# The first rope unit moves one stage ahead, the third one into the first head, and the broadcast of the feed-forward scales is cut in five

## The chip, the cores and the metric

The kernel runs on the eight cores of one Trainium2 chip, which are numbered 0 to 7; cores 0 to 3 lie on one die and 4 to 7 on the other. The time is that of the slowest core, in device microseconds (us). Before the change the median of three runs is 532.88 us (532.42 to 533.64).

## The reference, cut to what matters

The program is a small language-model tower of two layers over sequences of 512 tokens of width 512. What the change touches is the attention of the first layer and the weights of the feed-forward block behind it:

```python
# L0 attention: 16 heads, D_NOPE 128, D_ROPE 64, Q_LORA 384, KV_LORA 128
q = rmsnorm(hidden_states @ wq_a.T, q_norm_w) @ wq_b.T
q_nope, q_pe = (q[..., :D_NOPE], q[..., D_NOPE:])
q_pe = apply_rope(q_pe, cos, sin)            # x * c + rot * s
k_pe = apply_rope(k_pe[:, :, None, :], cos, sin)
scores = jnp.einsum('bqhd,bkhd->bhqk', qf, kf) * SCALE      # causal
attn = jnp.einsum('bhqk,bkhd->bqhd', softmax(scores), v)
# L0 feed-forward: both weights are quantised to 8 bits by row
scale = jnp.maximum(jnp.max(jnp.abs(w), axis=-1, keepdims=True) / 127.0, EPS)
wq = jnp.clip(jnp.round(w / scale), -127.0, 127.0) * scale
```

The feed-forward weights are w_gate_up (2816 x 512) and w_down (512 x 1408). Their row scales are 2816 + 512 = 3328 numbers.

## The kernel before, in words

Each sequence is shared by two cores. The program runs in stages with a barrier of all engines between them: **e** (embedding, layer norm, the latents of queries and keys, and products of weights that make one 384-row query weight per head; 0 to 91 us), **a** (attention of the first layer, head after head; 91 to 344 us), **f** (the quantised feed-forward block), and then attention and feed-forward of the second layer. Inside a stage each of the engines PE, ACT, DVE, POOL and SP runs an instruction list that is written out by hand; they meet in semaphores only. SP issues the transfers, all of them into one queue, and a wait in its list holds up every transfer behind it.

**Rope units.** The position part of the queries is made for two heads and 256 tokens at a time; unit j is pair j//2 of heads and half j%2 of the tokens. A unit is nine matmuls on PE (`query_rope`, L1229 to L1231, PS<-OPS,WRH and WRL), then on DVE one product with the cosines (L1062, QPC), four with the sines (L1065, QPF) and a sum (L1068), on ACT the high part (L1164, QPS), and on DVE the low part twice (`rope_low`, L1074, QPS). All matmuls work on numbers split into a high and a low part. It needs the table TRIG (512 KB, loaded at L325 in stage e) and the pair's weights WRH and WRL, which POOL splits (L301, L303). Three units are made ahead of the loop over heads (0 and 1 at the start of stage a, 2 at the start of head 0), after which each head h below 13 makes unit h + 3.

**A head** on PE: `scores` in four row tiles (L1229 to L1231, L1274 to L1276), the turning of the probabilities (`turn`, L1285, L1288), the latent query of the head after (`query_latent`, nine matmuls of 512 columns on WH and WL), the rope unit, the values and the output product. DVE takes the row maxima of the scores (L1081, NMX), reciprocals of sums (L1087, RSUM) and the low parts PTL (L1095), QNL (L1053) and OTL (L1103). ACT takes exponentials and high parts. POOL multiplies each probability tile by 1/sum (`normalise`, L1031, PR; three tiles in a row and then the fourth), and splits the next query weight into WH and WL (L290, L292) when SP's load of it (WQ, L278) has landed.

**Feed-forward weights beside the heads.** They pass through a ring FW of three buffers. In heads 0 to 5 DVE takes row maxima, five pieces a head (L828, FAM); head 6 makes the scales and sends them to DRAM (`scale_scr`). From head 7 on POOL multiplies three pieces a head by the scales of their columns (`weight_mul`, L856, FW<-FW,SW), behind the fourth tile of `normalise` and ahead of the query weight's split. DVE rounds each piece in the head after (L861), at three places; the first 16 pieces are 128x704 of w1 (their scales are columns 704c to 704c+703 of SW with c = piece mod 4), the last 11 are 128x512 of w2 (columns 2816 to 3327). SW is the row of 3328 scales repeated on all 128 partitions, 1664 KB. It arrives in one transfer at head 8 of SP's list (L819), and again with the other scales (for stage f) at its end (L823).

SP's list runs a head ahead: `weight_sync(h)` first loads the pieces that POOL multiplies in head h - 1 (each waits for a buffer, which DVE's rounding sets free), then three pieces for the sums of the second feed-forward block (L789, WVO, absolute sums on ACT at L795), then what there is of scales. Ahead of it in the list stand WQ(h) and at even h the rope weights WR (L282).

## Time and profile before

| what | value |
|---|---|
| median of three runs | 532.88 us (532.42 to 533.64) |
| the profiled execution's own time | 531.6 us |
| its span on core 4, the slowest | 529.8 us |
| spans of cores 0 to 7 | 516.2, 520.7, 527.0, 525.3, 529.8, 527.2, 520.4, 523.6 us |
| mean granted TensorE clock, cores 0 to 7 | 0.974, 0.967, 0.963, 0.958, 0.920, 0.928, 0.969, 0.973 |
| busy in the span of core 4 | PE 88%, PEld 65%, DVE 70%, ACT 48%, POOL 37% |
| chain of waits that ended last | PE 49%, DVE 24%, ACT 11%, DMA 6%, POOL 3% |
| SW<-scale_scr | 2 transfers of 1664.0 KB, median 9.2 us from issue to landing |

A row of the timeline reads: start in us, duration in us, engine, line, operation, written tile <- read tiles, shape, count of like instructions in a row; in brackets the idle time of that engine ahead of the row and what ended it. SPq is SP's queue of transfers: its rows are issues and not the time that data moves. The granted clock is a share of full speed: 1.00 is TensorE's upper level (2.4 GHz), 0.50 its lower one (1.2 GHz), and a value between them is a mean over a stretch with both.

### The profile page before, as it was taken

How to read it: one execution, taken by the hardware profiler on the slowest of the kernel's cores; microseconds unless marked ns; L12 is line 12 of the kernel's file. 1: busy time of each engine (PE TensorE's matmuls, PEld its weight loads, DVE VectorE, ACT ScalarE, POOL GpSimd, SP SyncE). 2: the span in 40 equal slices, each digit the busy share in tenths (PEclk: the TensorE clock that was granted, in tenths of full speed). 3: DMA queues.
4: the chain of work that ended last, by engine and by line, in shares of the span. 5: the costliest groups of instructions: out<-in, count | busy, mean ns of one | idle time of the engine just before them, and what ended most of it. 6: DMA issues, size and time to landing. Idle time of an engine off the chain costs nothing.

```text
span 529.8 us, 7908 instructions; the slowest of 8 cores (516.2 to 529.8 us)
## 1 busy us (share of the span) xinstructions
PE 468.8 (88%) x2740; PEld 341.9 (65%) x2740; DVE 369.3 (70%) x787; ACT 256.6 (48%) x582; POOL 194.9 (37%) x252
## 2 busy tenths in 40 slices
...
GB/s 216 274 183 57 150 244 127 76 110 114 128 110 140 164 149 217 98 172 144 117 109 148 115 136 100 169 241 116 0 0 1 1 1 159 160 163 38 0 1 40
DMA packets 36406, 62.10 MB, mean 117 GB/s; under 512 B 3984, under 2 KB 17296, under 8 KB 36112
## 3 DMA queue, kind: packets, MB, share of 16 engines
...
## 4 chain that ended last, share of the span: by engine, by line
PE 49%; DVE 24%; ACT 11%; DMA 6%; issue 3%; POOL 3%; SPq 2%; PEldq 1%; POOLq 0%; ACTq 0%; PEld 0%; DVEq 0%
PE PS L1229 6%; PE PS L1231 5%; PE PS L1230 5%; DVE QPF L1065 4%; DVE QPS L1074 4%; PE PS L2089 4%; PE PS L624 3%; PE PS L650 3%; DVE NMX L1081 3%; DMA wqk_scr<-WQKE 3%; PE PS L1556 3%; ACT PR L1183 2%; PE PS L1755 2%; PE PS L1781 2%; PE PS L1756 2%
## 5 line engine op out<-in xcount | busy, mean ns | idle before, releaser
L1031 POOL TENSOR_SCALAR PR<-PR,RSUM 128x128 f32<-128x128 f32 (+1 forms) x64 | 35.0, 555 | 92.7 <-DVE RSUM L1087 92.5
L1183 ACT ACTIVATE PR<-PS,NMX 128x128 f32<-128x128 f32 (+1 forms) x64 | 33.5, 526 | 55.8 <-DVE NMX L1081 55.6
L856 POOL TENSOR_TENSOR FW<-FW,SW 128x704 f32<-128x704 f32 (+1 forms) x27 | 44.6, 1678 | 5.4 <-DMA SW<-scale_scr 4.8
L1229 PE MATMUL PS<-OPS,QNH 128*128 128x128 f32 (+1 forms) x64 | 26.6, 415 | 13.6 <-ACT PR L1183 9.4
L1172 ACT ACTIVATE PTH<-PS 128x256 fp32r<-128x256 f32 (+2 forms) x48 | 23.5, 490 | 27.5 <-PE PS L1288 27.5
L948 POOL TENSOR_SCALAR GW<-GW,WSC 128x1024 f32<-128x1024 f32 x16 | 18.6, 1164 | 46.6 <-DMA GW<-in_c_fc 28.3
L1095 DVE TENSOR_TENSOR PTL<-PS,PTH 128x256 fp32r<-128x256 f32 (+2 forms) x48 | 26.5, 552 | 8.6 <-ACT PTH L1172 8.1
L2089 PE MATMUL PS<-VB,PT 128*128 128x33 f32 x256 | 30.1, 273 | 0.8 <-DVE RS L1936 0.8
L2089 PEld LDWEIGHTS PS<-VB,PT 128*128 128x128 f32 x256 | 29.8, 192 | 1.3 <-issue 1.2
L1081 DVE TENSOR_REDUCE NMX<-PS 128x1 f32<-128x128 f32 (+1 forms) x64 | 29.3, 478 | 0.6 <-PE PS L1276 0.5
L1229 PE MATMUL PS<-VOH,OTH 128*128 128x512 f32 x64 | 27.1, 424 | 1.6 <-DVE OTL L1103 1.6
L1065 DVE TENSOR_TENSOR QPF<-PS,TRIG 32x256 f32<-32x256 f32 x64 | 26.9, 420 | 2.0
L795 ACT ACTIVATE WVO<-WVO 128x512 f32<-128x512 f32 x32 | 20.0, 626 | 16.4 <-DMA WVO<-in_c_projT 8.3
L609 PE MATMUL PS<-WKV,WQN 128*128 128x128 f32 x96 | 15.3, 299 | 13.9 <-DMA WOT<-in_woT 9.1
L1231 PE MATMUL PS<-VOH,OTL 128*128 128x512 f32 x64 | 26.5, 414 | 0.0
L1288 PE MATMUL PS<-CST,PR 128*128 128x128 f32 x144 | 25.5, 289 | 1.1 <-DVE PTL L1095 0.9
L1230 PE MATMUL PS<-VOL,OTH 128*128 128x512 f32 x64 | 26.4, 412 | 0.0
L1229 PE MATMUL PS<-PTH,OPS 128*128 128x256 f32 (+1 forms) x66 | 22.5, 341 | 3.6 <-DVE PTL L1095 3.6
L1087 DVE RECIPROCAL RSUM<-SUM 128x1 f32<-128x1 f32 x64 | 8.8, 156 | 23.4 <-ACT PR L1183 23.2
L624 PE MATMUL PS<-MSK,TAB 128*32 128x512 bf16 x384 | 23.8, 386 | 0.9 <-DVE MSK L497 0.9
L609 PEld LDWEIGHTS PS<-WKV,WQN 128*128 128x128 f32 x96 | 12.9, 205 | 17.4 <-DMA WOT<-in_woT 9.1
L1229 PE MATMUL PS<-OPS,WH 128*128 128x512 f32 x48 | 22.0, 457 | 2.1 <-DVE OTL L1103 2.1
...
## 6 DMA issues: line engine op xcount, KB each, us to landing
...
FW<-in_w1T SPq DMA_DIRECT2D x16, 352.0 KB, 3.4
...
SW<-scale_scr SPq DMA_DIRECT2D x2, 1664.0 KB, 9.2
```

The source lines that it names most:

```text
L609: mm = eng.matmul(PS[:, QK_BANK, k * P:(k + 1) * P], WQN[:, u, k * P:(k + 1) * P], WKV[:, u, 0, :], start=True, stop=True)
L624: mm = eng.matmul(PS[32 * r:32 * r + 32, n % 2, :], TAB[:, part, q, :], MSK[:, q, r * S:(r + 1) * S], start=(q == 0 and part == 0), stop=( ...
L856: eng.tensor_tensor(w, w, piece_rows(i)[0], ALU.mult).then_inc(fw_mul, 1)
L1031: eng.tensor_scalar(PR[:, i, 0:(i + 1) * P], PR[:, i, 0:(i + 1) * P], RSUM[:, u, i:i + 1], 1.0, ALU.mult, ALU.mult).then_inc(pn_ready, 1)
L1065: eng.tensor_tensor(QPF[other:other + ROPE // 2, :], rope_psum(j)[r:r + ROPE // 2, :], TRIG[r:r + ROPE // 2, 1, q], ALU.mult).then_inc(qp_ ...
L1081: eng.tensor_reduce(NMX[:, u, i:i + 1], PS[:, bank, col:col + (i + 1) * P], AX, ALU.max, negate=True)\
L1095: eng.tensor_tensor(PTL[:, 0:i + 1, i * P:(i + 1) * P], PS[:, PTB, col:col + (i + 1) * P].rearrange("p (k q) -> p k q", q=P), PTH[:, 0:i + ...
L1183: eng.activation(PR[:, i, 0:(i + 1) * P], PS[:, bank, col:col + (i + 1) * P], ACT.Exp, bias=NMX[:, u, i:i + 1], accum_out=SUM[:, u, i:i + ...
L1229: eng.matmul(out, lhs[0], rhs[0], start=start, stop=False, skip_group_check=skip)
L1230: eng.matmul(out, lhs[0], rhs[1], start=False, stop=False, skip_group_check=skip)
L1231: return eng.matmul(out, lhs[1], rhs[0], start=False, stop=stop, skip_group_check=skip)
L2089: mm = eng.matmul(PS[:, 6 + m % 2, r * (HD + 1):(r + 1) * (HD + 1)], PT1[:, m % 3, r, c * P:(c + 1) * P], VB[:, c, hp, :], start=(c == 0), ...
```

## The change

Three things change. (1) Unit 0 of the rope moves into stage e, on PE behind `weights(10)`, on DVE around `low(2)`, on ACT behind `weights(12)`; so that it can, the load of TRIG is issued earlier, SP's wait on it goes, and POOL splits the first rope weights ahead of `rms(2)`. (2) In stage a DVE starts with `query_low(0, 0)` and unit 1; unit 2's matmuls stay near the start on PE, while on DVE unit 2 moves from the start of head 0 to behind `query_low(1)`. (3) SW is filled by five transfers, one for each group of columns, each with its own semaphore: four of 128x704 (352 KB) and one of 128x512 (256 KB). Of the first filling three are issued where the one was, and two a head later; of the second, two are issued at h = 14, two at h = 15 and one at the end.

```diff
@@ e_sync @@
                 if h == 6:
                     for p in range(2):
                         rope_weights(eng, p)
+                    eng.dma_start(TRIG[:, :, :], a["consts"][:, C_ROPEQ:].rearrange("p (r n) -> p r n", r=2))\
+                       .then_inc(trig_loaded, 16)
                 if h == 8:
...
-                    eng.dma_start(TRIG[:, :, :], a["consts"][:, C_ROPEQ:].rearrange("p (r n) -> p r n", r=2))\
-                       .then_inc(trig_loaded, 16)
-            eng.wait_ge(trig_loaded, 16)
@@ e_pool @@
             rstd(3)
+            split_rope_weights(eng, 0)
             rms(2)
-            split_rope_weights(eng, 0)
@@ ACT in stage e @@
             weights(12)
+            rope_high(eng, 0)
             squares(3)
@@ DVE in stage e @@
             rope_key(2)
+            eng.wait_ge(trig_loaded, 16)
+            rope(eng, 0)
             low(2)
+            rope_low(eng, 0)
@@ PE in stage e @@
-            weights(10, 11)
+            weights(10)
+            eng.wait_ge(h_ready, NT)
+            eng.wait_ge(lo_ready, 2 * LOS)
+            query_rope(eng, 0)
+            weights(11)
@@ weight_sync @@
+        def scale_rows(eng, row, *chunks):
+
+            for c in chunks:
+                q = slice(c * CUT, min((c + 1) * CUT, ROWS1 + ROWS2))
+                eng.dma_start(SW[:, q], scale_scr[row:row + 1, q].to_broadcast([P, q.stop - q.start])).then_inc(fw_rows[c], 16)
...
             if h == SCALE_AT + 2:
                 eng.wait_ge(fw_scr, 64)
-                eng.dma_start(SW[:, :], scale_scr[1:2].to_broadcast([P, ROWS1 + ROWS2])).then_inc(fw_rows, 16)
+                scale_rows(eng, 1, 0, 1, 2)
+            if h == SCALE_AT + 3:
+                scale_rows(eng, 1, 3, 4)
+            if h == NH - 2:
+
+                eng.wait_ge(fw_mul, KT * 4)
+                scale_rows(eng, 0, 0, 1)
+            if h == NH - 1:
+                scale_rows(eng, 0, 2, 3)
             if h == NH:
 
                 eng.wait_ge(fw_mul, TURNED)
-                eng.dma_start(SW[:, :], scale_scr[0:1].to_broadcast([P, ROWS1 + ROWS2])).then_inc(fw_rows, 16)
+                scale_rows(eng, 0, 4)
@@ weight_mul @@
-            if i == NATURAL:
-                eng.wait_ge(fw_rows, 16)
+            eng.wait_ge(fw_rows[(i - NATURAL) % 4 if i < NATURAL + KT * 4 else 4], 16)
@@ a_dve @@
-            rope(0)
-            rope_low(0)
             query_low(0, 0)
-            rope(1)
-            rope_low(1)
+            rope(eng, 1)
+            rope_low(eng, 1)
...
-                if h == 0:
-                    rope(2)
...
                 if more:
                     query_low(h + 1, 1 - u)
+                if h == 0:
+                    rope(eng, HALF_AHEAD - 1)
...
                 weight_dve(eng, h, 3)
+                if h == 0:
+                    rope_low(eng, HALF_AHEAD - 1)
```

DVE, from the opening of stage a to the first tile of head 0. QPC and QPF are the products of a rope unit, QPS its low parts, QNL the low part of the latent query, NMX the row maxima of scores. Before:

```order
L1062 TENSOR_TENSOR QPC<-PS,TRIG 128x256 [waits qp_ps,s_open]
L1065 TENSOR_TENSOR QPF<-PS,TRIG 32x256 x4
L1068 TENSOR_TENSOR QPF<-QPF,QPC 128x256 [waits qp_prod]
L1074 TENSOR_TENSOR QPS<-QPF,QPS 64x256 [waits qp_hi]
L1074 TENSOR_TENSOR QPS<-QPF,QPS 64x256
L1053 TENSOR_TENSOR QNL<-PS,QNH 128x512 [waits qn_hi]
L1062 TENSOR_TENSOR QPC<-PS,TRIG 128x256 [waits qp_ready,qp_ps]
L1065 TENSOR_TENSOR QPF<-PS,TRIG 32x256 x4
L1068 TENSOR_TENSOR QPF<-QPF,QPC 128x256 [waits qp_prod]
```

And after it:

```order
L1116 TENSOR_TENSOR QNL<-PS,QNH 128x512 [waits qn_hi,s_open]
L1038 TENSOR_TENSOR QPC<-PS,TRIG 128x256 [waits qp_ready,qp_ps]
L1041 TENSOR_TENSOR QPF<-PS,TRIG 32x256 x4
L1044 TENSOR_TENSOR QPF<-QPF,QPC 128x256 [waits qp_prod]
L1050 TENSOR_TENSOR QPS<-QPF,QPS 64x256 [waits qp_hi]
```

The eight instructions of unit 0 have left the head of this stage.

DVE in the second half of head 0. PTL is the low part of turned probabilities, FAM a row maximum of a weight piece. Before:

```order
L828 TENSOR_REDUCE FAM<-FW 128x1 [waits fw_in2]
L1074 TENSOR_TENSOR QPS<-QPF,QPS 64x256 [waits qp_hi]
L1074 TENSOR_TENSOR QPS<-QPF,QPS 64x256
L1093 TENSOR_TENSOR PTL<-PS,PTH 128x128 [waits pt_hi]
L1095 TENSOR_TENSOR PTL<-PS,PTH 128x2x128
L1053 TENSOR_TENSOR QNL<-PS,QNH 128x512 [waits qn_hi]
L828 TENSOR_REDUCE FAM<-FW 128x1 [waits fw_in0]
L1095 TENSOR_TENSOR PTL<-PS,PTH 128x3x128 [waits pt_hi]
```

And after it:

```order
L849 TENSOR_REDUCE FAM<-FW 128x1 [waits fw_in2]
L1134 TENSOR_TENSOR PTL<-PS,PTH 128x128 [waits pt_hi]
L1136 TENSOR_TENSOR PTL<-PS,PTH 128x2x128
L1116 TENSOR_TENSOR QNL<-PS,QNH 128x512 [waits qn_hi]
L1038 TENSOR_TENSOR QPC<-PS,TRIG 128x256 [waits qp_ready,qp_ps]
L1041 TENSOR_TENSOR QPF<-PS,TRIG 32x256 x4
L1044 TENSOR_TENSOR QPF<-QPF,QPC 128x256 [waits qp_prod]
L849 TENSOR_REDUCE FAM<-FW 128x1 [waits fw_in0]
L1050 TENSOR_TENSOR QPS<-QPF,QPS 64x256 [waits qp_hi]
L1050 TENSOR_TENSOR QPS<-QPF,QPS 64x256
L1136 TENSOR_TENSOR PTL<-PS,PTH 128x3x128 [waits pt_hi]
```

All of unit 2 on DVE now stands between QNL of head 1 and the low part of the third turned tile; before, its products stood ahead of head 0's first FAM row.

SP at h = 8 and h = 9. FW is the ring, WVO the pieces for the sums, SW the scales, WQ the query weights of the head after, WR rope weights. Before:

```order
L760 DMA FW<-in_w1T 128x704 [waits fw_used] x3
L789 DMA WVO<-in_c_fc 128x512 [waits gs_used,vo_ready_pool] x3
L819 DMA SW<-scale_scr 128x3328 [waits fw_scr]
L278 DMA WQ<-wqk_scr 128x384 [waits wl_ready]
L760 DMA FW<-in_w1T 128x704 [waits fw_used] x3
L789 DMA WVO<-in_c_fc 128x512 [waits gs_used,vo_ready_pool] x3
L278 DMA WQ<-wqk_scr 128x384 [waits wl_ready]
L282 DMA WR<-in_wpe 128x3x128 [waits rl_ready]
```

And after it:

```order
L767 DMA FW<-in_w1T 128x704 [waits fw_used] x3
L796 DMA WVO<-in_c_fc 128x512 [waits gs_used,vo_ready_pool] x3
L814 DMA SW<-scale_scr 128x704 [waits fw_scr]
L814 DMA SW<-scale_scr 128x704 x2
L278 DMA WQ<-wqk_scr 128x384 [waits wl_ready]
L767 DMA FW<-in_w1T 128x704 [waits fw_used] x3
L796 DMA WVO<-in_c_fc 128x512 [waits gs_used,vo_ready_pool] x3
L814 DMA SW<-scale_scr 128x704
L814 DMA SW<-scale_scr 128x512
L278 DMA WQ<-wqk_scr 128x384 [waits wl_ready]
L282 DMA WR<-in_wpe 128x3x128 [waits rl_ready]
```

Columns 2112 to 3327 of the scales, which were part of the one transfer, are now two transfers behind three waiting ring loads and three WVO loads, and ahead of the next WQ and WR. In the same way two pieces of 128x704 of the second filling now stand ahead of the WQ loads at h = 15.

## Rows read from the trace of the kernel before

**Rows 1.** Stretches of core 4: busy time (count) by engine, PEclk, DMA share, GB/s.

```profile
102.20:111.60 9.40, 8.15 (x22) 6.19 (x23) 7.60 (x21) 3.63 (x12) 2.08 (x4) 0.50 0.33 90
240.00:344.00 104.00, 98.14 (x496) 82.64 (x496) 75.79 (x168) 53.71 (x147) 64.01 (x71) 0.81 0.45 132
```

**Rows 2.** Timeline of stage e from 72 us: PE.

```profile
76.01 0.91 PE L609 MATMUL PS<-WKV,WQN 128*128 128x128 f32 x6 [1.86 <-ACT WQKE L383]
```

**Rows 3.** Timeline of stage e: DVE.

```profile
78.70 0.29 DVE L545 TENSOR_TENSOR OPS<-PS,OPS 128x128 fp32r<-128x128 f32 x1 [5.67 <-ACT OPS L415]
...
84.16 0.23 DVE L533 TENSOR_TENSOR KR<-PS,CST 128x64 f32<-128x64 f32 x1 [3.30 <-PE PS L651]
```

**Rows 4.** Timeline of stage e: POOL.

```profile
73.14 0.19 POOL L346 TENSOR_SCALAR MSQ<-SSQ 128x2 f32<-128x2 f32 x1 [4.70 <-ACT SQ L399]
```

**Rows 5.** Timeline of stage e: ACT.

```profile
84.16 0.28 ACT L397 ACTIVATE SQ<-PS 128x128 f32<-128x128 f32 x1 [3.30 <-PE PS L651]
```

**Rows 6.** Timeline of the start of stage a: DVE.

```profile
92.58 0.42 DVE L1062 TENSOR_TENSOR QPC<-PS,TRIG 128x256 f32<-128x256 f32 x1 [1.88 <-PE PS L1231]
93.03 1.77 DVE L1065 TENSOR_TENSOR QPF<-PS,TRIG 32x256 f32<-32x256 f32 x4
94.84 0.43 DVE L1068 TENSOR_TENSOR QPF<-QPF,QPC 128x256 f32<-128x256 f32 x1
96.25 0.87 DVE L1074 TENSOR_TENSOR QPS<-QPF,QPS 64x256 fp32r<-64x256 f32 x2 [0.98 <-ACT QPS L1164]
97.16 0.69 DVE L1053 TENSOR_TENSOR QNL<-PS,QNH 128x512 fp32r<-128x512 f32 x1
```

**Rows 7.** Timeline of head 0: PE.

```profile
91.13 0.38 PE L1229 MATMUL PS<-OPS,WRH 128*128 128x256 f32 x1 [1.45 <-SPq L157]
...
102.28 0.69 PE L1229 MATMUL PS<-OPS,QNH 128*128 128x384 f32 x1 [2.76 <-DVE QPS L1074]
```

**Rows 8.** Timeline of heads 7 and 8: SP's issues.

```profile
206.90 0.42 SPq L819 DMA_DIRECT2D SW<-scale_scr  x1
...
225.59 5.18 SPq L760 DMA_DIRECT2D FW<-in_w1T  x3
...
232.25 0.42 SPq L278 DMA_DIRECT2D WQ<-wqk_scr  x1
```

**Rows 9.** Timeline of heads 7 and 8: POOL.

```profile
218.09 5.36 POOL L856 TENSOR_TENSOR FW<-FW,SW 128x704 f32<-128x704 f32 x3 [4.77 <-DMA SW<-scale_scr]
...
230.94 5.48 POOL L856 TENSOR_TENSOR FW<-FW,SW 128x704 f32<-128x704 f32 x3
237.82 0.60 POOL L290 TENSOR_SCALAR WH<-WQ 128x384 fp32r<-128x384 f32 x1 [1.40 <-DMA WQ<-wqk_scr]
...
241.38 1.39 POOL L1031 TENSOR_SCALAR PR<-PR,RSUM 128x128 f32<-128x128 f32 x3
```

**Rows 10.** Timeline of heads 7 and 8: DVE.

```profile
218.41 1.66 DVE L1068 TENSOR_TENSOR QPF<-QPF,QPC 128x256 f32<-128x256 f32 x1
...
220.99 2.74 DVE L1074 TENSOR_TENSOR QPS<-QPF,QPS 64x256 fp32r<-64x256 f32 x2 [0.20 <-ACT QPS L1164]
...
231.62 1.58 DVE L1010 TENSOR_TENSOR VOL<-WVO,VOH 128x512 fp32r<-128x512 f32 x1
```

**Rows 11.** Transfers issued from 225 to 245 us: count, KB each, median us to landing.

```profile
FW<-in_w1T SPq DMA_DIRECT2D x5, 352.0 KB, 3.2
...
WQ<-wqk_scr SPq DMA_DIRECT2D x1, 192.0 KB, 5.5
WR<-in_wpe SPq DMA_DIRECT2D x1, 192.0 KB, 6.5
```

**Rows 12.** Timeline of head 9: PE.

```profile
242.27 0.35 PE L1285 MATMUL PS<-CST,PR 128*128 128x128 f32 x1 [0.25 <-POOL PR L1031]
```

**Rows 13.** Timeline of head 9: ACT.

```profile
251.50 0.63 ACT L795 ACTIVATE WVO<-WVO 128x512 f32<-128x512 f32 x1 [3.75 <-DMA WVO<-in_c_fc]
```

**Rows 14.** Timeline of head 14: POOL.

```profile
313.91 1.42 POOL L1031 TENSOR_SCALAR PR<-PR,RSUM 128x128 f32<-128x128 f32 x3
```

More of the change, by code:

```diff
@@ L1004, in out_count, with split_product, rope, rope_low @@
             return h + 1 + (part or 0)
+        def split_product(eng, out, lhs, rhs, start, stop, skip=False):
+            eng.matmul(out, lhs[0], rhs[0], start=start, stop=False, skip_group_check=skip)
+            eng.matmul(out, lhs[0], rhs[1], start=False, stop=False, skip_group_check=skip)
+            return eng.matmul(out, lhs[1], rhs[0], start=False, stop=stop, skip_group_check=skip)
+        def rope(eng, j):
+            q = slice((j % 2) * HALF, (j % 2 + 1) * HALF)
+            eng.wait_ge(qp_ps, j + 1)
+            if j:
+                eng.wait_ge(qp_ready, 2 * j)
+            eng.tensor_tensor(QPC[:, :], rope_psum(j), TRIG[:, 0, q], ALU.mult).then_inc(qp_prod, 1)
+            for r in range(0, P, ROPE // 2):
+                other = r ^ (ROPE // 2)
+                eng.tensor_tensor(QPF[other:other + ROPE // 2, :], rope_psum(j)[r:r + ROPE // 2, :],
+                                  TRIG[r:r + ROPE // 2, 1, q], ALU.mult).then_inc(qp_prod, 1)
+            eng.wait_ge(qp_prod, ROTATIONS * (j + 1))
+            eng.tensor_tensor(QPF[:, :], QPF[:, :], QPC[:, :], ALU.add).then_inc(qp_sum, 1)
+        def rope_low(eng, j):
+            eng.wait_ge(qp_hi, 2 * j + 2)
+            for e in range(2):
+                eng.tensor_tensor(rope_stack(j, e)[rows_of(1 - e), :], QPF[rows_of(e), :],
+                                  rope_stack(j, e)[rows_of(e), :].bitcast(F32), ALU.subtract).then_inc(qp_ready, 1)
+        def rope_high(eng, j):
+            eng.wait_ge(qp_sum, j + 1)
+            for e in range(2):
+                eng.activation(rope_stack(j, e)[rows_of(e), :], QPF[rows_of(e), :], ACT.Copy).then_inc(qp_hi, 1)
+        def query_rope(eng, j):
+            p, i = divmod(j, 2)
+            q = slice(i * HALF, (i + 1) * HALF)
+            eng.wait_ge(rl_ready, p + 1)
+            for k in range(QK):
+                mm = split_product(eng, rope_psum(j), (WRH[:, p % 2, k, :], WRL[:, p % 2, k, :]),
+                                   (OPS[:, QH + k, q], OPS[:, QLO + k, q]), k == 0, k == QK - 1)
+            mm.then_inc(qp_ps, 1)
         def weights_low(eng, h):
@@ L1158, in query_high @@
                 eng.activation(QNH[:, u, :], PS[:, QB, :], ACT.Copy).then_inc(qn_hi, 1)
-            def rope_high(j):
-                eng.wait_ge(qp_sum, j + 1)
-                for e in range(2):
-                    eng.activation(rope_stack(j, e)[rows_of(e), :], QPF[rows_of(e), :], ACT.Copy).then_inc(qp_hi, 1)
             def turned_high(h, u, i):
@@ L1212, in a_act @@
                 weights_high(h, u)
+                if h == 0:
+                    rope_high(eng, HALF_AHEAD - 1)
                 pieces = head_sums(h)
```

66 lines of the change are left out of this document (16 added, 50 removed).

## The prediction, made before the changed kernel had run

> **What bounds the kernel now.** I read the cores' spans first: core 4 ends last (529.8 us) and core 0 ends 13.6 us earlier with the same work. The page's stretches by engine come next: PE 88% busy, DVE 70%. Averages don't price this change, since it touches the head of stage a and heads 7 to 9 and 14, so the rest is read from timelines of these places. In the first 9.4 us of real work in head 0 the granted clock is 0.50, the lower level, and from 240 to 344 us it is 0.81 on this core [rows 1]. At the opening of stage a PE soon waits for DVE: 2.76 us for the low rope parts [rows 7]. At head 7 POOL waits 4.77 us for the scales, and the multiplications then run beside DVE work that is stretched [rows 9, 10]. At head 9 POOL comes out of its splits straight into `normalise` with no idle time, and PE waits 0.25 us for that [rows 9, 12]: there POOL is on the path, with no slack on core 4.
>
> **Part 1, unit 0 in stage e.** Nothing is removed; nine matmuls, six + two DVE instructions and two on ACT move. PE: nine matmuls fit in under the 1.45 us that lie between PE's opening matmul at 91.13 and DVE's first product at 92.58 [rows 6, 7]; behind `weights(10)` PE idles 1.86 us [rows 2]. DVE: 0.42 + 1.77 + 0.43 = 2.62 us [rows 6] ahead of `low(2)`, which has 5.67 us idle before it, and 0.87 behind it, in 3.30 us of idle [rows 3]. POOL: the split goes ahead of `rms(2)`, into 4.70 us of idle [rows 4]. ACT: two copies in 3.30 us of idle [rows 5]. TRIG's issue moves two weight products up SP's list, behind the first rope weights, so it has landed when DVE wants it. Cost 0. If the cover were gone, PE's matmuls would come 1.2 us late or DVE's 2.6 would; the third tile is on the path of stage e, so the bound is 0 to +2.
>
> **Part 2, the opening of stage a.** Before, DVE's QNL of head 0 stands behind unit 0: it starts at 97.16. Now it is first, and waits for nine matmuls of 512 columns, about twice the opening unit's 256: between 1.45 and 2.9 us from 91.13, I take 2.5, and 0.5 for ACT's high part: 94.1, or 3.0 us earlier. Everything behind it, unit 1, its low part and the first row maxima, is 3.0 earlier. PE's wait of 2.76 ahead of the third score tile [rows 7] ends on the same chain and shrinks by about 1, as PE itself starts 1.2 us of matmuls less.
> Unit 2's work does not go, it moves: 2.62 + 0.87 = 3.5 us of DVE come back in the second half of head 0, between QNL of head 1 and PTL of the third turned tile. It was in head 0 before too, ahead of the first maximum that PE's third tile feeds, so DVE's total in head 0 is the same; but PE now waits these 3.5 us or a little more for that PTL, ahead of its fourth turn. DVE is the busiest there (7.60 of 9.40 us [rows 1], with PE at half its clock). Gain at a like clock: between 1.4 (cold before and after: PE's part at the lower level stays) and 2.9 (warm in both). If the shorter wait keeps the clock up where before it fell, PE's 8.15 us busy at 0.50 would be 4.1, of which DVE's own 7.60 hides most: at best 4.4 in all. I take -2.9, range -1 to -4.4.
>
> The row shows that PE's 2.76 us of waiting stand ahead of a stretch at 0.50 [rows 1, 7]. The Trainium skill, page "TensorE: Matmul & The Clock Gate", section "HAM oscillation — how this bites in real kernels", says that a wait of PE for its next operand lets the clock fall, and that the matmuls behind it start cold. By that rule the sum depends on which waits grow: the one here gets shorter, a new one of some 4 us comes in head 9 (below); the trace agrees at this place.
>
> **Part 3, first filling of SW, head 7.** The one transfer is issued at 206.90 and POOL starts at 218.09 [rows 8, 9], 11.1 us later. Chunk 0 is 352 of 1664 KB and first: it can land some 4 to 5 us sooner (the other 1312 KB no longer stand before its semaphore), near 213.5 to 214. POOL has idled 4.77 us there, since its last tile; nothing of POOL's behind is on the path on core 4. What it brings is on DVE: beside the multiplications the sum takes 1.66 against 0.43, and the low parts 2.74 against 0.87 [rows 6, 10]: 3.1 us. The multiplications now meet other instructions, of which VOL is one that took 1.58 beside them in head 8 against 0.69 for a like QNL [rows 6, 10]: 0.9. Gain 2.2; bounds 0 (the same stretch elsewhere) and 3.1.
>
> The stretched rows are a fact of the trace. "SBUF — State Buffer" of the Trainium skill, section "Who interferes with whom", says that only the port pair shared by GpSimd and VectorE contends, and that it is held for a whole instruction. By it an instruction reading PSUM and SBUF would not be blocked: QPC, the four QPF (1.78) and QNL pass, and the price would move off DVE, 3.1 in place of 2.2.
>
> **Part 4, first filling, head 8.** The price. Chunks 3 and 4 are put behind three ring loads, the third of which waits for DVE's rounding (the group runs 225.59 to 230.77), and behind three WVO loads. So chunk 3 is issued in WQ's place, at 232.25 [rows 8]. It lands like WQ did, 5.5 us (WR, issued behind it, 6.5; the ring's transfers of the same size 3.2) [rows 11]: at 237.8. POOL's first multiplication of head 8 (piece 3, which now waits for chunk 3) started at 230.94 [rows 9], so it is 6.9 late. POOL's 1.40 of waiting for WQ behind it is absorbed (WQ is issued 0.9 later, but POOL later still). So `normalise` of head 9 is 5.5 late, and as it has no idle ahead of it and PE waits for it [rows 9, 12], PE is 5.5 late, one to one. Bounds by landing at 3.2 and 6.5: +3.2 and +6.5. What queues behind POOL's waiting instruction: the splits into WH and WL (the query of head 10), then `normalise`; for both PE waits, then ACT and DVE. SP's next ring loads wait for roundings and move along.
>
> **Part 5, head 9.** ACT waits 3.75 us for a WVO piece there [rows 13], and DVE behind it; this wait is on the loads' side, which don't move with PE, so some comes back: -0.8, bounds -0.3 to -1.6. PE's new idle time is about 5.5 + 0.25 us. With nine + nine + twelve matmuls behind the wait at the lower level PE needs twice the time; in head 0 the 8.15 busy us at 0.50 would be 4.1 [rows 1], a difference of 4, part of it under DVE. Here I take +1.5, bounds 0 to +2.5.
>
> **Part 6, second filling.** At h = 15 704 KB stand ahead of WQ; at the rate of the group (352 KB in 3.2 us [rows 11], of which a part is latency) WQ lands about 1.9 us later. On core 4 `normalise` follows the splits with no idle [rows 14], and PE has a slack of nearly that: +0.5, bounds 0 to +1.9. At the end of the stage only 256 KB are left of 1664; nobody waits for it before either: 0. Eight more DMA issues on SP, 0.42 us each [rows 8], lie in its idle time: 0. Each `weight_mul` waits on its own semaphore: 0.
>
> **Sum.** -2.9 - 2.2 + 5.5 - 0.8 + 1.5 + 0.5 + 0 = +1.6 on the profiled execution's own 531.6 us (span 529.8 and 1.8 around it): 533.2. The median of the runs stands 1.3 above the profiled one, so the forecast is 532.9 + 1.6 = 534.5 us.
>
> **Rivals.** (A) Faster: chunk 3 lands in time. Its place is SP's list at h = 9, its price the landing. If it lands as the ring's transfers do, 3.2 us from issue, head 8 costs 3.2; PE's wait is then near 3, and the clock's 1.5 falls away: -2.9 - 2.2 + 3.2 - 0.3 = -2.2, 530.7 us. With the clock's price gone, it decides at a cost of 5.1 for head 8; with it, at 3.9, that is at a landing 3.9 us from the issue. For it: the same size in 3.2 us; against: in this place of the list the two rows show 5.5 and 6.5. (B) No change: POOL's lateness meets 1 us of slack on the core that then ends last, and the clock costs 1.0 and not 1.5: 1.6 - 1.0 - 0.5 = +0.1, 533.0. For it: core 4 leads the next core by only 2.6 us of span; against: it is core 4's rows that show no slack [rows 9]. (C) Slower by more: the opening gives only 1.4 (cold before and after), head 9's wait costs 2.5 in clock, and head 14 its 1.9: -1.4 - 2.2 + 5.5 - 0.8 + 2.5 + 1.4 = +5.0, 537.9 us. For it: 0.81 over the 104 us from 240 [rows 1] shows how easily core 4 falls; against: the same number means that there is less to lose. (D) The change doesn't do what it says in stage e: the gap of 1.86 us is filled when the query latents aren't ready, `low(2)` comes 1 to 2 late, and all else as in the sum: 536. Or chunks 0 to 2 share the engines and land together, so that head 7 gives 1 in place of 2.2: 535.6.
>
> **Chances.** Forecast 0.42, own range 532.6 to 536.5. (A) 0.25, (B) 0.14, (C) 0.12, (D) 0.07. What a measurement can tell from no change is about 0.2%, 1.1 us. Faster by more: most of (A) and a little of the forecast, 0.29. Within: part of (A), most of (B), the low edge of the forecast, 0.24. Slower: 0.47. Range at 8 in 10: from (A)'s 530.7 less a little to (C), 530.3 to 538.3.
>
> **What would show it.** DVE's first row of stage a is QNL near 94, and head 0 ends 2 to 4 us earlier: part 2 right. The wait of PE behind `weights(10)` shrinks without `low(2)` being later: part 1. First multiplication at head 7 near 214, DVE's sum and low parts short: part 3. POOL's row of three multiplications at head 8 with 5 to 7 us of idle put down to DMA SW, and PE's first turn of head 9 waiting 4 to 6 us for PR: part 4; if that idle is under 4, (A) is right. The granted clock of the stretch behind it tells of part 5, the rows at head 15's `normalise` of part 6. The prediction is wrong if DVE's rounding frees the ring's buffers sooner, so that chunk 3 is issued near the group's start, or if PE was not held by POOL on the core that ends last.

## The result: 1.45% slower

The changed kernel takes 1.0145 times as long as the one before (95% interval 1.0105 to 1.0186, from 20 runs of each). In some executions the cores of one die run longer at a lower clock, and the ratios and medians given here leave those out. On 532.9 us that is +7.7 us, 5.6 to 9.9. The forecast was +1.6 with a range up to 538.3, so its sign was right, and its size and the upper end of its range were wrong. The profiled execution took 540.18 us. Its cores ended at 534.6, 529.8, 537.0, 529.9, 525.5, 529.6, 538.3 and 533.2 us. Core 6 is now the last, and core 4, the last one before, is the first. Which core ends last thus changes from run to run. A mean over the eight cores is steadier: 523.8 us before, 532.2 after, +8.4.

So the table takes, on each core, the start of POOL's first `normalise` row (PR<-PR,RSUM) of every head, and the mean over eight cores of the steps between them. One execution of each kernel stands in it, in us.

| stretch | before | after | difference |
|---|---|---|---|
| start of the kernel to head 0's normalise | 106.9 | 101.3 | -5.6 |
| head 0 | 14.7 | 17.3 | +2.7 |
| heads 1 to 6 | 85.8 | 85.8 | 0 |
| head 7 | 17.0 | 14.8 | -2.2 |
| head 8 | 15.6 | 23.7 | +8.1 |
| head 9 | 14.6 | 14.7 | +0.1 |
| heads 10 to 12 | 44.5 | 44.9 | +0.3 |
| head 13 | 12.5 | 16.7 | +4.3 |
| head 14 | 11.6 | 11.8 | +0.2 |
| from head 15's normalise to the end | 200.5 | 201.1 | +0.6 |

The differences are taken before rounding. Four places carry it: the opening, and heads 7, 8 and 13. I read them on core 4, on which the rows of before stand. The first is the opening of stage a on DVE (start, duration, engine, line, tiles; idle time before it and what ended it in brackets):

```profile
95.33 0.69 DVE L1116 TENSOR_TENSOR QNL<-PS,QNH 128x512 fp32r<-128x512 f32 x1 [3.58 <-ACT QNH L1197]
...
99.54 0.87 DVE L1050 TENSOR_TENSOR QPS<-QPF,QPS 64x256 fp32r<-64x256 f32 x2 [0.92 <-ACT QPS L1057]
100.44 0.62 DVE L1122 TENSOR_REDUCE NMX<-PS 128x1 f32<-128x128 f32 x2
```

and on PE of the same core:

```profile
92.19 0.50 PE L1027 MATMUL PS<-OPS,WH 128*128 128x512 f32 x1 [1.45 <-SPq L157]
...
100.46 0.44 PE L1027 MATMUL PS<-OPS,QNH 128*128 128x384 f32 x1 [1.64 <-DVE QPS L1050]
...
113.33 1.09 PE L1304 MATMUL PS<-CST,PR 128*128 128x128 f32 x4 [4.53 <-DVE PTL L1136]
```

QNL stands 3.14 us behind PE's opening matmul (95.33 to 92.19); before it was 6.03 (97.16 to 91.13 [rows 6, 7]). That is 2.9 us gained, as forecast. PE's wait for the low rope parts fell from 2.76 [rows 7] to 1.64, and a new one of 4.53 us stands ahead of the last turn, where unit 2 now sits on DVE. The stretches of the same core (busy time and count by engine, granted clock, DMA share, GB/s) show the clock ahead of that wait and around it:

```profile
100.00:109.40 9.40, 6.99 (x36) 5.16 (x36) 7.53 (x20) 3.92 (x12) 4.11 (x7) 1.00 0.46 127
...
109.00:118.00 9.00, 4.67 (x21) 4.51 (x21) 8.30 (x18) 2.75 (x6) 2.70 (x4) 0.62 0.16 45
```

On this core the stretch of slow clock has moved from ahead of the last turn to around it (before: 0.50 from 102.2 to 111.6 [rows 1]). Nothing was lost ahead of it: PE's first matmul of stage a starts at 91.0 us on the mean of the cores, before and after. From there to the end of head 0 it is 30.6 us before and 27.7 after.

Unit 0 in stage e stands on DVE as forecast, in the gap ahead of `low(2)`:

```profile
76.37 0.42 DVE L1038 TENSOR_TENSOR QPC<-PS,TRIG 128x256 f32<-128x256 f32 x1 [2.29 <-PE PS L1029]
...
79.75 0.29 DVE L545 TENSOR_TENSOR OPS<-PS,OPS 128x128 fp32r<-128x128 f32 x1 [0.69 <-ACT OPS L414]
```

0.69 us of idle time are left of 5.67 [rows 3], so `low(2)` still waits for ACT and not for the rope.

SP's issues at h = 9, on core 4:

```profile
224.91 1.33 SPq L796 DMA_DIRECT2D WVO<-in_c_fc  x3
226.28 1.51 SPq L814 DMA_DIRECT2D SW<-scale_scr  x2
227.85 0.59 SPq L278 DMA_DIRECT2D WQ<-wqk_scr  x1
```

POOL in heads 7 and 8:

```profile
210.56 5.48 POOL L876 TENSOR_TENSOR FW<-FW,SW 128x704 f32<-128x704 f32 x3 [0.80 <-DMA SW<-scale_scr]
...
234.85 5.25 POOL L876 TENSOR_TENSOR FW<-FW,SW 128x704 f32<-128x704 f32 x3 [9.84 <-DMA SW<-scale_scr]
240.08 0.50 POOL L290 TENSOR_SCALAR WH<-WQ 128x384 fp32r<-128x384 f32 x1
...
243.47 1.65 POOL L1094 TENSOR_SCALAR PR<-PR,RSUM 128x128 f32<-128x128 f32 x3
```

At head 7 POOL waits 0.80 us and not 4.77 [rows 9]. DVE at that place, first VOL before the change (alone), then VOL and the low parts of the rope after it (beside the multiplications):

```profile
214.60 0.68 DVE L1010 TENSOR_TENSOR VOL<-TOK,VOH 128x512 fp32r<-128x512 f32 x1
```

```profile
211.04 1.77 DVE L1073 TENSOR_TENSOR VOL<-TOK,VOH 128x512 fp32r<-128x512 f32 x1
...
217.24 1.27 DVE L1050 TENSOR_TENSOR QPS<-QPF,QPS 64x256 fp32r<-64x256 f32 x2 [0.20 <-ACT QPS L1057]
```

At head 8 it waits 9.84 us, where before it had no wait, and PE then waits for it:

```profile
244.61 0.48 PE L1301 MATMUL PS<-CST,PR 128*128 128x128 f32 x1 [6.15 <-POOL PR L1094]
```

In the transfers issued from 226 to 228 us (count, KB each, us from issue to landing) the late chunk takes 8.4 us, and all that is issued beside it 8.0 to 8.7:

```profile
SW<-scale_scr SPq DMA_DIRECT2D x1, 352.0 KB, 8.4
WVO<-in_c_fc SPq DMA_DIRECT2D x1, 256.0 KB, 8.0
SW<-scale_scr SPq DMA_DIRECT2D x1, 256.0 KB, 8.7
WQ<-wqk_scr SPq DMA_DIRECT2D x1, 192.0 KB, 8.1
```

Head 13, where the first two transfers of the second filling stand ahead of WQ; SP:

```profile
306.22 0.90 SPq L814 DMA_DIRECT2D SW<-scale_scr  x2
307.16 0.43 SPq L278 DMA_DIRECT2D WQ<-wqk_scr  x1
```

POOL's split behind it, and PE's turn behind that:

```profile
315.48 0.51 POOL L290 TENSOR_SCALAR WH<-WQ 128x384 fp32r<-128x384 f32 x1 [6.30 <-DMA WQ<-wqk_scr]
```

```profile
317.96 0.47 PE L1301 MATMUL PS<-CST,PR 128*128 128x128 f32 x1 [4.35 <-POOL PR L1094]
```

Before, POOL's `normalise` followed the splits without idle time too [rows 14], but the splits had waited 1.25 us for WQ and not 6.30:

```profile
312.15 0.52 POOL L290 TENSOR_SCALAR WH<-WQ 128x384 fp32r<-128x384 f32 x1 [1.25 <-DMA WQ<-wqk_scr]
```

Now PE waits 4.35 us behind them.

Landings differ between cores, so I read them on all eight, as means of the time from issue to landing:

| transfer | before | after |
|---|---|---|
| heads 8/9: chunk 3 of SW (in WQ's old place) | | 9.0 (8.4 to 10.0) |
| heads 8/9: WQ | 5.6 (4.6 to 6.1) | 9.4 (8.1 to 11.0) |
| head 13: WQ | 4.7 (3.8 to 5.8) | 8.1 (5.2 to 9.5) |

How far such a mean differs from one execution to the next can be read from kernels with the same transfers at a place. Four (the changed kernel, the transfers alone, the second filling at the end, and WQ ahead of the scales) have the same list at head 8: chunk 3 landed at 9.0 to 9.6 us and head 8 took 23.7 to 24.4. Five (the changed kernel, the transfers alone, the first filling at h = 8, and the two runs that move the late chunks or one of them) have the same list at head 13: WQ landed at 6.6 to 8.3 and head 13 took 15.2 to 16.8. The changed kernel's 16.7 is at the upper end of these, so the early pieces of the second filling cost 2.7 to 4.3 us, and not 4.3 every time.

### The profile page after: what moved, and what is told of

It is laid out like the page before. It is cut to its first block, busy times and chain, and to the rows that moved or that the text cites. A ratio compares the mean times of both kernels' runs of the same rounds, so it can differ in the third digit from the quotient of the medians.

```text
span 538.3 us, 7946 instructions; the slowest of 8 cores (525.5 to 538.3 us)
## 1 busy us (share of the span) xinstructions
PE 463.3 (86%) x2740; PEld 339.5 (63%) x2740; DVE 369.1 (69%) x787; ACT 255.9 (48%) x582; POOL 194.3 (36%) x252
## 4 chain that ended last, share of the span: by engine, by line
PE 45%; DVE 28%; ACT 9%; POOL 5%; DMA 5%; issue 5%; PEldq 1%; SPq 1%; POOLq 0%; ACTq 0%; PEld 0%; DVEq 0%
PE PS L2105 5%; PE PS L1027 5%; DVE QPF L1041 4%; PE PS L1029 4%; PE PS L1028 4%; PE PS L653 3%; PE PS L2093 3%; DVE QPS L1050 3%; DVE NMX L1122 2%; PE PS L627 2%; PE PS L1571 2%; DVE MSK L497 2%; DVE QPF L1044 2%; PE PS L2081 2%; ACT PR L1216 2%
## 5 line engine op out<-in xcount | busy, mean ns | idle before, releaser
L1205 ACT ACTIVATE PTH<-PS 128x256 fp32r<-128x256 f32 (+2 forms) x48 | 23.5, 490 | 28.1 <-PE PS L1304 28.0
L2105 PEld LDWEIGHTS PS<-VB,PT 128*128 128x128 f32 x256 | 35.2, 221 | 1.1 <-issue 0.9
L2105 PE MATMUL PS<-VB,PT 128*128 128x33 f32 x256 | 35.1, 297 | 0.7 <-DVE RS L1952 0.7
L1027 PE MATMUL PS<-OPS,QNH 128*128 128x128 f32 (+1 forms) x64 | 25.5, 398 | 11.9 <-ACT PR L1216 9.7
L1941 DVE TENSOR_REDUCE NM<-PS 128x2 f32<-128x1024 f32 x16 | 19.6, 1222 | 12.4 <-PE PS L2081 12.1
L1027 PE MATMUL PS<-VOH,OTH 128*128 128x512 f32 x64 | 26.0, 406 | 2.0 <-DVE OTL L1144 2.0
L627 PE MATMUL PS<-MSK,TAB 128*32 128x512 bf16 x384 | 25.4, 404 | 2.2 <-DVE MSK L497 2.2
L1304 PEld LDWEIGHTS PS<-CST,PR 128*128 128x128 f32 x144 | 18.2, 145 | 11.8 <-issue 6.0
L1128 DVE RECIPROCAL RSUM<-SUM 128x1 f32<-128x1 f32 x64 | 9.2, 158 | 23.8 <-ACT PR L1216 23.6
L1029 PE MATMUL PS<-VOH,OTL 128*128 128x512 f32 x64 | 25.3, 395 | 0.0
L1028 PE MATMUL PS<-VOL,OTH 128*128 128x512 f32 x64 | 25.2, 394 | 0.0
```

Of the source, the lines that this page charges most:

```text
L627: mm = eng.matmul(PS[32 * r:32 * r + 32, n % 2, :], TAB[:, part, q, :], MSK[:, q, r * S:(r + 1) * S], start=(q == 0 and part == 0), stop=( ...
L1027: eng.matmul(out, lhs[0], rhs[0], start=start, stop=False, skip_group_check=skip)
L1028: eng.matmul(out, lhs[0], rhs[1], start=False, stop=False, skip_group_check=skip)
L1029: return eng.matmul(out, lhs[1], rhs[0], start=False, stop=stop, skip_group_check=skip)
L1304: mm = eng.transpose(PS[:, PTB, col + k * P:col + (k + 1) * P], PR[:, i, k * P:(k + 1) * P], ident)
L2105: mm = eng.matmul(PS[:, 6 + m % 2, r * (HD + 1):(r + 1) * (HD + 1)], PT1[:, m % 3, r, c * P:(c + 1) * P], VB[:, c, hp, :], start=(c == 0), ...
```

## The experiments

My theory after the result, P: the rope part gains 3 us; the loss is two landings on POOL's path, chunk 3 at head 8 and WQ at head 13, and all parts add. R: the moved rope unit costs time or clock in a later stretch. Q, F, S and T are about what sets a landing; each stands with its run. "Sum to head 15" below is the mean over the cores of head 15's normalise in one profiled execution, 323.2 before and 331.1 in the changed kernel.

### The rope part alone

The changed kernel, with SW in one transfer as before.

```diff
-                scale_rows(eng, 1, 0, 1, 2)
-            if h == SCALE_AT + 3:
-                scale_rows(eng, 1, 3, 4)
+                eng.dma_start(SW[:, :], scale_scr[1:2].to_broadcast([P, ROWS1 + ROWS2])).then_inc(fw_rows, 16)
```

> The kernel before with the rope part of the change alone (unit 0 in stage e, unit 2 moved in head 0); the scales arrive in one transfer as before. Theory P (the loss is two late transfers on POOL's path, the rope part gains): 3.0 us faster than before, ratio about 0.994; first normalise of head 0 5 to 6 us earlier, head 0 itself 2.5 to 3 us longer, heads 7, 8 and 13 as before. Rival R (the moved rope unit costs clock or time in a later stretch): same or slower than before.

Measured: ratio to before 0.9971 (0.9929 to 1.0012). Start and head 0 together 119.3 us against 121.6, heads 7, 8 and 13 at 17.3, 15.9 and 12.1, sum to head 15 319.8: 3.4 us ahead. The timed ratio can't be told from 1, so the timing alone confirms neither P's gain nor R's "same as before". Its upper end, 1.0012, is 0.6 us: the rope part is not where the 7.7 us were lost. In the profile nothing later got longer up to head 15, as P has it. Behind head 15 this execution took 202.7 us against 200.5, and other kernels with the rope part took 199.9 to 203.4 there, so this is not put down to the change.

### The transfers alone

The kernel before with the five transfers of the change.

```diff
-                eng.dma_start(SW[:, :], scale_scr[1:2].to_broadcast([P, ROWS1 + ROWS2])).then_inc(fw_rows, 16)
+                scale_rows(eng, 1, 0, 1, 2)
+            if h == SCALE_AT + 3:
+                scale_rows(eng, 1, 3, 4)
```

> The kernel before with the five transfers alone, no move of the rope. Theory P: 2.2 us gained in head 7, 8.2 lost in head 8, 4 lost in head 13: 10 to 11 us slower, ratio about 1.020. Rival R: at most 6 us slower, as the rest of the loss would belong to the rope part.

Measured: executions of 543.06 and 548.00 us against a median of 532.48 for the kernel before. Head 7 14.5, head 8 24.0, head 13 16.8, sum to head 15 334.2, +10.9, within P's 10 to 11 and far from R's 6. POOL's row is that of the changed kernel:

```profile
237.76 5.21 POOL L869 TENSOR_TENSOR FW<-FW,SW 128x704 f32<-128x704 f32 x3 [10.89 <-DMA SW<-scale_scr]
```

The two parts are independent and add: -3.4 and +10.9 make +7.5, and the changed kernel has +7.9.

### All of the first filling at h = 8

```diff
-                scale_rows(eng, 1, 0, 1, 2)
-            if h == SCALE_AT + 3:
-                scale_rows(eng, 1, 3, 4)
+                scale_rows(eng, 1, 0, 1, 2, 3, 4)
```

> The changed kernel, but all five transfers of the first filling are issued at h = 8, in order, behind one another; the second filling as changed. Theory P: POOL's wait of 9.8 us at head 8 goes, head 8 back to 15.6 us or a little more, head 7 still near 14.8: about 8 us faster than the changed kernel, so 0 to +1 against before. Rival Q (the transfers' bytes in the queue cost as much wherever they stand): WQ or the ring's loads come late instead and head 7 or 8 stays 4 us or more too long.

Measured: ratio 0.9981 (0.9937 to 1.0026). Head 7 14.7, head 8 16.3, and POOL's row of head 8 has no wait:

```profile
207.66 5.48 POOL L874 TENSOR_TENSOR FW<-FW,SW 128x704 f32<-128x704 f32 x3 [0.17 <-DMA SW<-scale_scr]
...
222.09 5.48 POOL L874 TENSOR_TENSOR FW<-FW,SW 128x704 f32<-128x704 f32 x3
```

The gain of head 7 does not need the late chunks: the split by semaphores brings it, since chunk 0 has its own landing. Q falls. Of head 8's +8.1, 7.5 us are the place of two transfers in SP's list. The interval lies wholly below that of the changed kernel, so the timing shows it too.

### All of the second filling at the end

```diff
-            if h == NH - 2:
-
-                eng.wait_ge(fw_mul, KT * 4)
-                scale_rows(eng, 0, 0, 1)
-            if h == NH - 1:
-                scale_rows(eng, 0, 2, 3)
...
-                scale_rows(eng, 0, 4)
+                scale_rows(eng, 0, 0, 1, 2, 3, 4)
```

> The changed kernel, but all five transfers of the second filling are issued at the end of the stage's list, behind the last multiplication; the first filling as changed. Theory P: head 13 back to 12.5 us from 16.7, nothing lost at the end of the stage since nobody waited for the whole 1664 KB there before: 4 us faster than the changed kernel, about +4 against before. Rival: the end of stage a or the opening of stage f gets longer by 2 us or more, which is what the early pieces saved.

Measured: ratio 1.0074 (1.0022 to 1.0127). Head 13 12.7 and not 16.7, head 14 10.9, and from head 15 to the end 200.0 against 201.1. Taking the pieces early had brought nothing. The interval overlaps with that of the changed kernel, so this rests on the profile; the timing agrees in direction.

### WQ ahead of the scales at head 13

The two transfers stand behind WQ of head 15 and not ahead of it; nothing else differs from the changed kernel.

```diff
-            if h == NH - 2:
-
-                eng.wait_ge(fw_mul, KT * 4)
-                scale_rows(eng, 0, 0, 1)
@@ a_sync @@
                     head_weights(eng, h % 2, h)
+                if h == NH - 1:
+                    eng.wait_ge(fw_mul, KT * 4)
+                    scale_rows(eng, 0, 0, 1)
```

> The changed kernel with one exchange in SP's list: the first two transfers of the second filling stand behind WQ of head 15, not ahead of it. Theory P (WQ's landing holds POOL and through it normalise of head 14): POOL's wait of 6.3 us for WQ falls to about 1.3 and head 13 back from 16.7 to 12.5 us; all else as changed, near 4 us faster than the changed kernel. Rival: the sum of bytes that SP has in flight counts, whatever the order, and head 13 stays over 15 us, or head 14 takes up the 4 us.

Measured in one profiled execution (531.20 us): head 13 13.1, head 14 11.4. POOL waits 1.46 us for WQ:

```profile
315.27 0.51 POOL L290 TENSOR_SCALAR WH<-WQ 128x384 fp32r<-128x384 f32 x1 [1.46 <-DMA WQ<-wqk_scr]
```

The same bytes, one place later in the list, cost 0.6 us and not 2.7 to 4.3. What counts there is what stands ahead of WQ.

### The same bytes, but not one row repeated

The ten transfers keep place and size and read rows of a weight. The kernel then leaves out the scales: it multiplies by other numbers, and its result is not the program's.

```diff
-                eng.dma_start(SW[:, q], scale_scr[row:row + 1, q].to_broadcast([P, q.stop - q.start])).then_inc(fw_rows[c], 16)
+                eng.dma_start(SW[:, q], (a["w1T"][row * P:(row + 1) * P, q] if c < 4 else a["w2T"][row * P:(row + 1) * P, :])).then_inc(fw_rows[c], 16)
```

> The changed kernel with the same ten transfers of the same size at the same places, but each reads 128 different rows of a weight in place of one row of scales repeated for all partitions (the products are then of other numbers). Theory S (a transfer lands late by the bytes in flight around it): the first of the two late ones still lands about 8.4 us after its issue, POOL waits near 9.8 us at head 8, head 8 lasts 23.8 us and head 13 16.7 us. Theory T (the repeated row is slow to read): landing near 5.5 us as forecast, POOL's wait near 7, head 8 about 21 us and head 13 about 14.5 us.

Measured in one execution: between the two. Chunk 3 lands 7.4 us after its issue on the mean of the cores (6.3 to 8.5) against 9.0, WQ of head 13 6.4 against 8.1; head 8 lasts 22.3, head 13 15.1. On core 4:

```profile
233.40 5.25 POOL L876 TENSOR_TENSOR FW<-FW,SW 128x704 f32<-128x704 f32 x3 [9.32 <-DMA SW<-in_w1T]
```

At head 8 these numbers lie outside what four kernels with the repeated row gave (9.0 to 9.6, 23.7 to 24.4). So 6.6 of the 8.1 us there are bytes in a full queue and its place in the list, and about 1.5 go with the repeated row. At head 13 they do not stand apart: kernels with the repeated row had WQ at 6.6 to 8.3 and head 13 at 15.2 to 16.8, so nothing is shown of the repeated row there. Why a repeated row lands later was not tried further.

### The late chunks ahead of the sums' pieces

```diff
+            if h == SCALE_AT + 3:
+                scale_rows(eng, 1, 3, 4)
             for i in head_sums(h - 1):
                 sum_load(eng, i)
```

> The changed kernel, but the two late transfers of the first filling stand ahead of the three WVO loads of h = 9 (768 KB), still behind the ring's waiting loads; they are issued 1.3 us sooner. Theory F (what is queued ahead sets the landing): chunk 3 lands 4 to 5 us from its issue and not 8.4, head 8 lasts about 18.5 us and not 23.8. Theory S (all transfers in flight share the engines, before and behind alike): it still takes near 8 us, head 8 about 22.5 us.

Measured in one execution: chunk 3 lands 6.1 us from its issue on the mean, but from 3.8 on core 2 to 8.3 on core 1; head 8 lasts 19.9 us. Between F (18.5) and S (22.5), and nearer to F. With 768 KB less ahead of it, it gained 2.9 us in landing and 1.3 in issue, and these 4.2 are near what head 8 gained (3.8). The spread over the cores stays unexplained.

### One late chunk in place of two

```diff
-                scale_rows(eng, 1, 0, 1, 2)
+                scale_rows(eng, 1, 0, 1, 2, 4)
             if h == SCALE_AT + 3:
-                scale_rows(eng, 1, 3, 4)
+                scale_rows(eng, 1, 3)
```

> The changed kernel, but chunk 4 of the first filling (256 KB) goes with the first three at h = 8, and chunk 3 alone is late, in its place behind the WVO loads. Theory F (only what is queued ahead counts): chunk 3 lands 8.4 us from its issue as before, head 8 23.8 us. Theory S (what is queued behind shares the engines): about 1 us sooner, head 8 near 22.8 us.

Measured in one execution: chunk 3 lands 8.4 us from issue on the mean (7.3 to 9.3) and not 9.0; head 8 lasts 23.2, 0.5 less. This lies between F (23.8) and S (22.8), and the difference is no larger than that between executions with the same list at head 8 (23.7 to 24.4), so the run does not decide whether the 256 KB behind it count. Either way they are worth far less than the place ahead of the 768 KB, which gave 3.8. But F alone doesn't give the number. WQ at that place of before had the same loads ahead of it and landed at 5.6. Chunk 3 with 160 KB more in its own transfer takes 8.4. Of these 2.8 us the run with plain rows puts about 1.6 on the repeated row; the rest is left to the bytes, and was not taken apart.

### Both repairs together

All five of the first filling at h = 8, all five of the second at the end, and the rope part.

```diff
-                scale_rows(eng, 1, 0, 1, 2)
-            if h == SCALE_AT + 3:
-                scale_rows(eng, 1, 3, 4)
+                scale_rows(eng, 1, 0, 1, 2, 3, 4)
...
-                scale_rows(eng, 0, 4)
+                scale_rows(eng, 0, 0, 1, 2, 3, 4)
```

> The rope part, all five transfers of the first filling at h = 8, all five of the second at the end. Theory P adds the parts per mean core: -3.0 (opening), -2.2 (head 7), +0.7 (head 8), 0 (head 13): 4.5 us faster than before, ratio 0.991 to 0.993. Rival (gains are given back at the barrier by the core that ends last, whose clock falls): ratio 0.997 or more, as in the run with the rope part alone.

Measured: ratio 0.9948 (0.9890 to 1.0006); sum to head 15 316.7, 6.5 us ahead of before and 2 more than P's sum. The timed ratio is smaller than the gain to head 15 and its interval touches 1, so this run doesn't decide between the two theories. The profiled execution spent 203.4 us behind head 15, against 199.9 in the next one, which has the same code there.

### The last two chunks ahead of the ring's loads

```diff
+            if h == SCALE_AT + 3:
+                scale_rows(eng, 1, 3, 4)
             for i in head_pieces(h):
                 ring_load(eng, i)
```

> As the combined kernel, but the last two transfers of the first filling are issued at h = 9 ahead of the ring's loads, that is behind WQ of head 9, which then has 608 KB less ahead of it. Theory P: chunk 3 lands well before 230 us and POOL never waits for it; head 8 loses its 0.7 us where WQ's landing caused it: 0 to 0.7 us faster than the combined kernel, ratio to before 0.990 to 0.993. Rival: the order of these transfers doesn't matter once they are ahead of the waiting loads: within 0.3 us of the combined kernel.

Measured: ratio 0.9918 (0.9878 to 0.9959), faster than both kernels; sum to head 15 317.1. SP issues them at 204.48, 13.6 us before the first of the waiting loads, and POOL finds them landed:

```profile
204.48 1.19 SPq L814 DMA_DIRECT2D SW<-scale_scr  x2
218.05 5.18 SPq L767 DMA_DIRECT2D FW<-in_w1T  x3
```

POOL of the same kernel:

```profile
208.94 5.50 POOL L870 TENSOR_TENSOR FW<-FW,SW 128x704 f32<-128x704 f32 x3
...
223.40 5.48 POOL L870 TENSOR_TENSOR FW<-FW,SW 128x704 f32<-128x704 f32 x3
```

Head 8 is 16.0, the same as in the combined kernel: the forecast 0.7 us did not come. Against the kernel of the step above, the order of these transfers makes no difference that these runs tell.

### Unit 2 of the rope back at the start of head 0

```diff
                 u, more = h % 2, h + 1 < NH
+                if h == 0:
+                    rope(eng, HALF_AHEAD - 1)
                 weight_dve(eng, h, 0)
...
                     query_low(h + 1, 1 - u)
-                if h == 0:
-                    rope(eng, HALF_AHEAD - 1)
```

> The fastest kernel so far (scales ahead of the ring's loads, second filling at the end) with unit 2 of the rope back at the start of head 0, on DVE and ACT. Theory P (the gain of the opening is unit 0's, as DVE's total in head 0 is the same): first normalise of head 0 later by 2.6 us, head 0 shorter by as much, sum within 0.3 us of the fastest. Rival (the move is what brings the gain: with it PE's clock stays up in head 0): the sum of opening and head 0 is 1 to 3 us longer.

Measured: ratio to before 0.9867 (0.9804 to 0.9929); opening and head 0 together 118.5 us against 119.4, sum to head 15 315.9 against 317.1. P's sum within 0.3 misses by 0.9, on the other side from the rival. But 0.6 of this lies ahead of stage a, where the two kernels are the same. From PE's first matmul of stage a it is 28.1 us against 28.4, within P's 0.3. In the run with unit 2 moved, all eight cores have PE's wait of 4.5 us for unit 2. Four of them took 17.3 us for head 0 and four 18.7 to 18.9. What sets the second four apart is an earlier stretch at the lower clock, which is over before that wait begins (here the wait on core 4, and the clock of the early stretch on core 4 and on core 0, one of the quicker ones):

```profile
112.41 1.09 PE L1298 MATMUL PS<-CST,PR 128*128 128x128 f32 x4 [4.54 <-DVE PTL L1130]
```

```profile
99.60:103.00 3.40, 3.33 (x10) 2.55 (x11) 1.75 (x6) 0.67 (x2) 1.40 (x3) 0.50 0.47 122
```

```profile
99.60:103.00 3.40, 2.92 (x17) 2.12 (x16) 2.54 (x7) 1.69 (x7) 1.39 (x3) 1.00 0.27 77
```

With unit 2 at the start the longest wait there is 1.97 us. On core 4 the clock is then at 1.00 from 112.4 to 122 us, but at 0.64 in the stretch before:

```profile
114.92 0.50 PE L1021 MATMUL PS<-PTH,OPS 128*128 128x512 f32 x1 [1.97 <-DVE PTL L1130]
```

```profile
99.60:109.00 9.40, 7.00 (x22) 4.78 (x23) 7.14 (x19) 4.20 (x11) 2.26 (x5) 0.64 0.44 125
```

So the move of unit 2 brings nothing that these runs tell. The 1.6 us between the two groups of cores go with the clock, but with a stretch ahead of unit 2's wait, and the changed kernel, with the same wait, has 17.3 us on all eight cores. The timing intervals overlap with those of the run before it, so that this version is faster than the one with unit 2 moved is not shown. That it is faster than the kernel before is measured, and the changed kernel is slower than that one. On PE the changed kernel also issues unit 2's matmuls behind one more score tile than before. No run took this apart from the move of unit 0.

## Why the prediction missed, step by step

The forecast +1.6 and the measured +7.7 differ by 6.1 us. The step that failed is the landing time, which stands in two terms of the sum.

- **Part 1, unit 0 in stage e, 0.** Right: DVE's `low(2)` still ends its wait on ACT, with 0.69 us to spare, and stage a opens at 91.0 us on the mean, as before.
- **Part 2, the opening, -2.9.** Right: -2.9 (-5.6 and +2.7). Its reason was half right. The move of unit 2 brings none of it: from the opening of stage a the run with unit 2 at its old place has the same sum. The stretch at the lower clock did not go. On core 4 it moved to the new wait, which the text had put at 3.5 us or a little more and which is 4.53.
- **Part 3, head 7, -2.2.** Right: 17.0 to 14.8. POOL started at 210.56, 6.2 us after the first chunk's issue, about as forecast. The low parts of the rope on DVE, 2.74 us before [rows 10], took 1.27, and VOL took 1.77 beside the multiplications.
- **Part 4, head 8, +5.5 (3.2 to 6.5).** Mechanism right, term too small: measured +8.1, outside its bounds. The failing step is "It lands like WQ did, 5.5 us". Chunk 3 landed at 9.0 on the mean. Put into the same working: 9.0 - 5.5 = 3.5 more, so +9.0, of which heads 8 and 9 together show 8.2. The row of WQ was one of 192 KB and of plain rows, read on core 4; the chunk is 352 KB, one row repeated, with 256 KB more behind it. Its upper bound, WR's 6.5, was a row of the same queue without the new bytes in it, so it was no bound at all.
- **Part 5, head 9, -0.8 + 1.5 = +0.7.** Measured +0.1. Both effects are there, and their prices can't be told apart. ACT's wait of 3.75 us for a WVO piece [rows 13] is gone from head 9; a wait of 4.88 us for one now stands in head 8, where POOL waits for the scales anyway. The clock fell as well. On core 0 the ten microseconds behind head 9's `normalise` are granted 1.00 before and 0.79 after. Nothing of it is needed in head 8: on core 4 POOL's new 9.84 us less the 1.40 that it no longer waits for WQ are 8.4, and its head 8 grew by 8.1. ACT in head 9, and core 0 before and after:

```profile
250.67 0.62 ACT L802 ACTIVATE WVO<-WVO 128x512 f32<-128x512 f32 x1
```

```profile
236.30:246.30 10.00, 9.81 (x59) 8.09 (x59) 8.06 (x17) 5.14 (x13) 7.53 (x7) 1.00 0.67 208
```

```profile
243.00:253.00 10.00, 8.90 (x44) 7.64 (x45) 5.38 (x12) 2.97 (x8) 8.76 (x9) 0.79 0.57 170
```

- **Part 6, second filling, +0.5 (0 to 1.9).** Too small by 3.8 in this pair of profiles, which have +4.3, and by 2.2 at least over the five kernels with the same list. The same error: 704 KB were taken at the rate of a group of landings, 1.9 us. WQ is issued 0.9 us later and lands 3.4 us later from its issue (4.7 to 8.1), together 4.3. Core 4's slack, which the text set against it, did not help; there too PE waits 4.35 us.

Parts 4 and 6 are short by 2.6 and 3.8 us, together 6.4, which is the whole miss of 6.1 and a little more. That the two agree so closely is in part chance, as the timed difference is known to 5.6 to 9.9 us and part 6 varies by 1.6 between profiles. Of the rivals none had it. (C) came nearest with +5.0, but for a reason that failed: its extra loss was a smaller gain at the opening and the clock in head 9, and the runs show the whole 2.9 at the opening and +0.1 in head 9. (Its sum takes 1.4 us for head 14 where its text names 1.9, with which it would be +5.5.) The value on which it leaned, 0.81 from 240 us on, also does not look like a mean over the two levels: core 4 was granted 0.81 in each shorter stretch there. In the changed kernel's profile no core was at 0.81 between 200 and 350 us. Core 4 before:

```profile
240.00:250.00 10.00, 9.38 (x44) 7.77 (x45) 7.89 (x18) 4.22 (x12) 7.84 (x9) 0.81 0.68 146
290.00:300.00 10.00, 10.00 (x56) 8.77 (x55) 8.26 (x16) 6.12 (x16) 7.06 (x6) 0.81 0.54 151
```

(A), which held that the chunk would land sooner, was wrong, but its deciding point can be checked. With the opening and head 7 measured at -5.1, head 8 would have had to cost less than that. It cost 4.3 with the late chunks ahead of the sums' pieces, at a mean landing of 6.1, and the sum to head 15 was then 323.5, about that of before.

The clock gate was weighed for part 2. The Trainium skill says in "TensorE: Matmul & The Clock Gate", section "HAM oscillation — how this bites in real kernels", that a wait of PE for its operands lets the clock fall and that the matmuls behind it start cold. The trace of the changed kernel agrees at head 0 of core 4, where the wait of 4.53 us stands in the stretch at 0.62, and the shorter one of 1.64 ahead of the one at 1.00. The length of a wait alone does not decide it in these traces: on core 4 of the run with the chunks ahead of the ring the same wait of 1.64 us stands ahead of the 0.50 shown above.

From the Trainium skill's "SBUF — State Buffer", section "Who interferes with whom", the text took that head 7 would gain 3.1. By that section a DVE instruction with two inputs in SBUF does contend with GpSimd's reads, and the text overlooked that VOL has two. VOL took 1.77 in the new place against 0.68 before, and head 7 gained 2.2. The traces agree with the rule, and with the value by which the sum went.
